# ScalarE writes the mask into PSUM for half of the attention maxima, and the maxima take four banks in turn

## Chip, cores and metric

One Trainium2 chip, all eight cores, each with eight of the 64 batch entries and its own copy of the weights. The metric is the device time of the slowest core in microseconds, from one launch.

## What is computed

A gated cross-attention block followed by a gated mixture of experts, for `x` of 64 x 256 x 256 and a context of 64 x 120 x 256, with 16 heads of 16 channels:

```
kp, qp, vp = (ctx @ Wk + bk), (layernorm(x) @ Wq + bq), (ctx @ Wv + bv)      # 16 heads each
att = einsum(qp, kp) / sqrt(16)
att = where(causal & mask, att, -1e9);  att = softmax(att)
x = x + tanh(g_xattn) * ((att @ vp) @ Wo + bo)
# then: router softmax, top 2 of 16 experts, capacity 32, silu-gated experts of 128 channels
x = x + tanh(g_ffn) * moe(layernorm(x))
```

The softmax needs the largest masked score of every query and head. The kernel computes it from a pass of scores of its own, which is the pass that the change touches.

## The kernel before

Every engine has its own instruction list, written out by hand, and semaphores join them. A core runs its eight entries `b` in a software pipeline: `step(b)` of each engine holds the attention of entry `b`, the inputs and projections of entry `b + 1`, and the attention output, residual and second norm of entry `b - 1`. Entry 0 is loaded and projected ahead of the loop. Behind the loop come the experts, in two groups of four entries, and the gathering of their rows.

The maxima of one entry are eight units, `maxima(b, ...)` on TensorE (L1192). Unit `u` stands for 128 queries (`t = u // 4`) and four heads (`quad = u % 4`). TensorE first writes the mask into a PSUM bank as a product (L1206: a diagonal matrix of 2^30 times `maskneg`, which is 0 or -1, repeated for four heads, 480 columns in bf16, `start=True`), then two products of queries and block-diagonal keys add to it (L1210, 240 columns each). VectorE reduces the bank to four maxima per query (L739). The banks are `ps["max"][u % 2]`, so unit `u` waits for the reduction of unit `u - 2`. GpSimd makes `maskneg` two entries ahead (L350).

TensorE's order in a step is: units 1 and 2 (`u` = 0, 1), turning of the next inputs (L1137), turning of the last entry's heads (L1258), units 3 and 4, key and value projection of the next entry (L1154), units 5 and 6, turning of the last entry's `y` (L1265), first half of the query projection (L1161), units 7 and 8, output projection of the last entry (L1272), turning of the maxima (`shifts`, L1219), second half of the query projection, scores (L1235, L1236) in four banks (`score_banks`, the two score banks and the two maxima banks), then the turning of normed rows (L1282), keys (L1174) and queries (L1188) for what follows, and the values (L1249).

VectorE's order is: units 1 and 2, low half of the inputs (L745), units 3 and 4, reading of `y` (L804, L807), key bias (L755), value bias (L762), units 5 to 8, low half of the keys (L767), residual (L813) with its moments (L697), query bias (L774), norms (L707) and query halves (L781, L789), keys into the block diagonal (L796, L797), norm of the entry after next (L707).

ScalarE's order is: copy of the turned inputs (L495), three load issues, for entries 2 to 5 the high half of normed rows (L561), key split (L500, needs the key bias), copy of turned `y` (L542), copies of the turned maxima (L514), eight exponentials (L519) with the query split (L507) in their midst, and the copies that follow them (L546, L526, L527, L537, L532, L491).

In `Steps`, `upto(name, n)` is the count that a semaphore has once the named step of entry `n` is done.

Of the kernel before, what the change touches and what calls it, by code (L numbers as in the profile page):

```python
# [34 lines left out]
P = 128  # L35
# [36 lines left out]
def build(nc, x, ctx_in, mask, g_x, g_f, Wk, bk, Wq, bq, Wv, bv, Wo, bo, w_r, w_fc, w_gate, w_proj,  # L72
          c_ident, c_upper, c_causal, c_iota, c_first, c_shift, out):
    st = ExitStack()
    with st:
# [6 lines left out]
        def steps(name, names):  # L82
# [111 lines left out]
        ps = {f: [st.enter_context(nc.psum_tensor(f"ps_{f}{j}", [P, 512], F32)) for j in range(2)]  # L194
              for f in ("in", "max", "score", "out")}
        score_banks = ps["score"] + ps["max"]
        rank_bank = (ps["in"][1], ps["score"][0])
        norm_bank = lambda b: ps["in"][0] if b < LAST else ps["out"][0]
        slot_banks = (ps["in"], ps["max"])
# [29 lines left out]
        pe_b = steps("pe_b", " ".join(f"max{u}" for u in range(8)) + " shT0 shT1")  # L229
        dve_b = steps("dve_b", " ".join(f"max{u}" for u in range(8)))  # L230
        act_b = steps("act_b", "shT0 shT1")
        pe_s = steps("pe_s", " ".join(f"s{u}" for u in range(8)))
        act_s = steps("act_s", " ".join(f"e{u}" for u in range(8)))
        pe_d = steps("pe_d", "pv0 pv1 yn0 yn1 yT wo x2T")
# [233 lines left out]
        def _(act):  # L468
# [42 lines left out]
            def shifts(b):  # L511
                for f in range(H // MH):
                    act.wait_ge(pe_b.sem, pe_b.upto(f"shT{f}", b))
                    nc.scalar.copy(shiftT[:, f, :], ps["max"][f][:, 0:T]).then_inc(act_b.sem, 1)  # L514

            def exps(b, units):
                for u in units:
                    act.wait_ge(pe_s.sem, pe_s.upto(f"s{u}", b))
                    nc.scalar.activation(pT[0:S2, 2 * u:2 * u + 2, :], score_banks[u % 4][0:S2, :]  # L519
                                         .rearrange("p (h t) -> p h t", h=2), ACT.Exp).then_inc(act_s.sem, 1)  # L520
# [83 lines left out]
            def step(b):  # L604
                prev, cur, nxt = b >= 1, b < B, b + 1 < B
                if nxt:
                    inputs_turned(b + 1)
                if b == 0:
                    act.wait_ge(shift_in, 16 * len(SHIFT))
                    nc.scalar.copy(shift[:, :, :], staged_shift.rearrange("p (j k) -> p j k", j=MH)).then_inc(act_c.sem, 1)  # L610
                if b + 2 < B:
                    load(b + 2)
                if 2 <= b < GB + 2:
                    high_half(b - 2)
                if nxt:
                    split_k(b + 1)
                if not cur:
                    slots_filled(0, 0)
                if prev:
                    heads_turned(b - 1)  # L620
                if cur:
                    shifts(b)
                    exps(b, range(2))
                if nxt:
                    split_q(b + 1)
                if cur:
                    exps(b, range(2, 4))
                if not cur:
                    for e in range(1, GB):
                        slots_filled(0, e)  # L630
                if cur:
                    exps(b, range(4, 8))
                if prev and cur:
                    norm_turned(b - 1)
                if nxt:
                    turn_k(b + 1)
                if b == GB:
                    logits_out(0)
                if cur:
                    values(b, 0)  # L640
                if nxt:
                    turn_q(b + 1, 0)
                if cur:
                    values(b, 1)
                if nxt:
                    turn_q(b + 1, 1)
                if b + 2 < B:
                    split_context(b + 2)
                if b == GB + 1:
                    exponentials(0)  # L650
# [40 lines left out]
        def _(dve):  # L691
# [41 lines left out]
            def maxima(b, units):  # L733

                s = b % 2
                for u in units:
                    t, quad = divmod(u, 4)
                    dve.wait_ge(pe_b.sem, pe_b.upto(f"max{u}", b))
                    V.tensor_reduce(shiftq[:, s, t, quad // 2, 4 * (quad % 2):4 * (quad % 2) + 4],  # L739
                                    ps["max"][u % 2][:, 0:4 * SP2].rearrange("p (h k) -> p h k", h=4),  # L740
                                    AX, ALU.max).then_inc(dve_b.sem, 1)

            def low_inputs(b):
# [372 lines left out]
        def _(pe):  # L1116
# [75 lines left out]
            def maxima(b, units):  # L1192
# [3 lines left out]
                pe.wait_ge(dve_k.sem, dve_k.upto("kTb", b))  # L1196
                for u in units:
                    t, quad = divmod(u, 4)
                    bank = ps["max"][u % 2]
                    if quad == 0:  # L1200
                        pe.wait_ge(act_a.sem, act_a.upto(f"qT{t}b", b))
                    if u >= 2:
                        pe.wait_ge(dve_b.sem, dve_b.upto(f"max{u - 2}", b))
                    elif b >= 1:
                        pe.wait_ge(act_s.sem, act_s.upto(f"e{6 + u}", b - 1))
                    mm(bank[:, 0:4 * SP2].rearrange("p (h k) -> p h k", h=4), bigident[:, :],  # L1206
                       maskneg[:, s, t, :].unsqueeze(1).broadcast_to([P, 4, SP2]), start=True, stop=False)
                    for p in range(2):
                        g = 2 * quad + p
                        ins = mm(bank[:, p * 2 * SP2:(p + 1) * 2 * SP2], qT[:, g, t * P:(t + 1) * P],  # L1210
                                 kbd[:, HP * g:HP * (g + 1), :].rearrange("p h k -> p (h k)"), start=False, stop=p == 1)
                    ins.then_inc(pe_b.sem, 1)

            def shifts(b):
# [331 lines left out]
```

## Time and profile before

| | us |
|---|---|
| time, median of 3 runs | 267.04 |
| lowest and highest | 266.28, 268.15 |
| profiled execution, its own time | 267.55 |
| span of its slowest core | 265.7 |
| spans of all cores | 258.6 to 265.7 |

The page is of the slowest core, core 3. Times in a timeline are from the start of the span; a row that merges several instructions gives the time from the first's start to the last's end. In square brackets stands the idle time of the engine just before, and what ended it. PE is TensorE's matmul, PEld its weight load. A matmul's end is modelled, so its duration reaches over the next one's start; the pace is read from starts.

### The profile page before, as it was taken

How to read it: one execution, taken by the hardware profiler on the slowest of the kernel's cores; microseconds unless marked ns; L12 is line 12 of the kernel's file. 1: busy time of each engine (PE TensorE's matmuls, PEld its weight loads, DVE VectorE, ACT ScalarE, POOL GpSimd, SP SyncE). 2: the span in 40 equal slices, each digit the busy share in tenths (PEclk: the TensorE clock that was granted, in tenths of full speed). 3: DMA queues.
4: the chain of work that ended last, by engine and by line, in shares of the span. 5: the costliest groups of instructions: out<-in, count | busy, mean ns of one | idle time of the engine just before them, and what ended most of it. 6: DMA issues, size and time to landing. Idle time of an engine off the chain costs nothing. (4 is left out here: it accounts for less than half of the span.)

```text
span 265.7 us, 5276 instructions; the slowest of 8 cores (258.6 to 265.7 us)
## 1 busy us (share of the span) xinstructions
PE 241.9 (91%) x2035; PEld 198.8 (75%) x2035; DVE 206.8 (78%) x471; ACT 130.8 (49%) x263; POOL 97.3 (37%) x143
## 2 busy tenths in 40 slices
PE   5848799989999999999998998999999898996994
PEld 1636688968988978978976986878987577972773
DVE  2298979879899899897899897655678894953755
ACT  2345185386395495485493393474243452144310
POOL 5294444045146246244244030100133088673320
PEclk9976999999999999999999999999999999999799
DMA  6871266443442533002000000000000585226235
GB/s 136 137 179 28 49 169 139 128 122 54 120 131 59 136 109 65 0 0 64 5 0 1 2 0 2 0 2 0 0 2 0 150 164 135 61 57 188 65 99 197
DMA packets 24823, 19.64 MB, mean 74 GB/s; under 512 B 4192, under 2 KB 24032, under 8 KB 24800
## 3 DMA queue, kind: packets, MB, share of 16 engines
q1 hardware_dynamic: 18896, 13.42, 20.3%
q10 hardware_dynamic: 4944, 3.28, 5.9%
q0 software_dynamic: 960, 2.62, 3.9%
q8 instruction: 16, 0.26, 0.4%
q14 instruction: 7, 0.06, 0.1%
HBM read 14.60 MB, written 4.72 MB: 73 GB/s over the span
## 5 line engine op out<-in xcount | busy, mean ns | idle before, releaser
L739 DVE TENSOR_REDUCE shiftq<-ps_max 128x4 fp32r<-128x480 f32 x64 | 39.0, 651 | 5.8 <-PE ps_max L1210 5.7
L1210 PE MATMUL ps_max<-kbd,qT 128*128 128x240 f32 x128 | 33.1, 368 | 0.0
L379 POOL TENSOR_TENSOR veps<-mv,epst 128x2 f32<-128x2 f32 x8 | 1.6, 196 | 72.9 <-DVE mv L702 72.9
L1206 PE MATMUL ps_max<-maskneg,bigident 128*128 128x480 bf16 x64 | 24.4, 382 | 2.5 <-DVE shiftq L739 2.5
L1210 PEld LDWEIGHTS ps_max<-kbd,qT 128*128 128x128 f32 x128 | 25.4, 199 | 1.3 <-issue 0.3
L1387 PE MATMUL ps_out<-wp,hid 128*32 128x256 f32 x256 | 18.6, 414 | 3.9 <-DVE kcat L964 2.0
L519 ACT ACTIVATE work<-ps_score 120x512 f32<-120x512 f32 x32 | 17.6, 612 | 6.6 <-PE ps_score L1236 6.6
L1188 PEld LDWEIGHTS ps_in<-ident_r,qcat 128*128 128x128 f32 x128 | 12.7, 145 | 9.7 <-DVE qcat L789 6.3
L532 ACT CAST qT<-ps_in 128x512 fp32r<-128x512 f32 x32 | 17.5, 605 | 2.4 <-PE ps_in L1188 2.3
L1188 PE MATMUL ps_in<-ident_r,qcat 128*128 128x128 f32 x128 | 15.0, 263 | 3.5 <-DVE qcat L789 3.3
L519 ACT ACTIVATE work<-ps_max 120x512 f32<-120x512 f32 x32 | 17.7, 625 | 0.0
L1387 PEld LDWEIGHTS ps_out<-wp,hid 128*32 128x32 f32 x256 | 8.3, 115 | 12.0 <-ACT xnT L601 2.5
L1249 PE MATMUL ps_out<-work,vext 120*32 120x256 f32 x256 | 16.9, 384 | 0.0
L1235 PE MATMUL ps_score<-qT,kbd 128*120 128x256 f32 x64 | 16.3, 288 | 0.6 <-ACT shiftT L514 0.6
L1235 PE MATMUL ps_max<-qT,kbd 128*120 128x256 f32 x64 | 16.6, 293 | 0.0
L1236 PE MATMUL ps_max<-shiftT,shift 128*120 128x256 f32 x64 | 15.9, 280 | 0.0
L1236 PE MATMUL ps_score<-shiftT,shift 128*120 128x256 f32 x64 | 15.8, 280 | 0.0
L1272 PE MATMUL ps_out<-back_rows,turn_rows 128*128 128x256 f32 x64 | 15.1, 379 | 0.0
L514 ACT CAST shiftT<-ps_max 128x256 fp32r<-128x256 f32 x16 | 5.2, 376 | 19.9 <-PE ps_max L1219 19.9
L500 ACT CAST kcat<-in_rows 120x512 fp32r<-120x512 f32 x8 | 5.0, 620 | 20.3 <-DVE in_rows L755 15.1
L789 DVE SCALAR_TENSOR_TENSOR qcat<-rows_qy,qscale,qcat 128x256 fp32r<-128x256 f32 x32 | 14.3, 506 | 0.0
L707 DVE TENSOR_SCALAR turn_rows<-xin,mv,rstd 128x256 f32<-128x256 f32 x16 | 11.7, 770 | 2.5 <-POOL rstd L360 1.2
(216 smaller groups left out, 670.4 us busy)
## 6 DMA issues: line engine op xcount, KB each, us to landing
wg<-in_L_ffn_w_gate SPq DMA_DIRECT2D x4, 512.0 KB, 5.4
wf<-in_L_ffn_w_fc SPq DMA_DIRECT2D x4, 512.0 KB, 7.2
wp<-in_L_ffn_w_proj SPq DMA_DIRECT2D x4, 512.0 KB, 8.2
xin<-in_x ACTq DMA_DIRECT2D x6, 256.0 KB, 2.9
out<-x SPq DMA_DIRECT2D x5, 256.0 KB
outputs<-staged SPq DMA_DIRECT2D x2, 512.0 KB, 4.5
out<-x ACTq DMA_DIRECT2D x3, 256.0 KB
in_rows<-in_ctx ACTq DMA_DIRECT2D x6, 120.0 KB, 3.8
```

The costliest lines, as they stand in the source:

```text
L519: nc.scalar.activation(pT[0:S2, 2 * u:2 * u + 2, :], score_banks[u % 4][0:S2, :] .rearrange("p (h t) -> p h t", h=2), ACT.Exp).then_inc(ac ...
L532: nc.scalar.copy(qT[:, 4 * f:4 * f + 4, t * P:(t + 1) * P], ps["in"][f][:, :].rearrange("p (g t) -> p g t", g=4)).then_inc(act_a.sem, 1)
L739: V.tensor_reduce(shiftq[:, s, t, quad // 2, 4 * (quad % 2):4 * (quad % 2) + 4], ps["max"][u % 2][:, 0:4 * SP2].rearrange("p (h k) -> p h ...
L789: ins = V.scalar_tensor_tensor(qcat[:, t, :, r, :], heads(qf[:, t, :]), qscale[:, b % 2, t:t + 1], qcat[:, t, :, 0, :], ALU.mult, ALU.subt ...
L1188: ins = tr(ps["in"][f][:, g * P:(g + 1) * P].bitcast(F32R), flat(qcat[:, t])[:, (4 * f + g) * P:(4 * f + g + 1) * P], ident_r[:, :])
L1206: mm(bank[:, 0:4 * SP2].rearrange("p (h k) -> p h k", h=4), bigident[:, :], maskneg[:, s, t, :].unsqueeze(1).broadcast_to([P, 4, SP2]), st ...
L1210: ins = mm(bank[:, p * 2 * SP2:(p + 1) * 2 * SP2], qT[:, g, t * P:(t + 1) * P], kbd[:, HP * g:HP * (g + 1), :].rearrange("p h k -> p (h k) ...
L1235: mm(dst, kbd[:, h, 0:S2], qT[:, u, :], start=True, stop=False)
L1236: ins = mm(dst, shift[:, h % MH, :], shiftT[:, h // MH, :], start=False, stop=True)
L1249: ins = mm(bank[32 * j:32 * (j + 1), (g % 2) * T:(g % 2 + 1) * T], vext[:, b % 2, 4 * g + j, :], pT[0:S2, 4 * g + j, :], start=True, stop= ...
L1272: ins = mm(ps["out"][1][:, t * C:(t + 1) * C], yT[:, c, t * P:(t + 1) * P], wo[:, c, :], start=c == 0, stop=c == CC - 1)
L1387: ins = mm(ps["out"][f][j * CAP:(j + 1) * CAP, (q % 2) * C:(q % 2 + 1) * C], hid[:, e, b * CAP:(b + 1) * CAP], wp[:, e, :], start=True, st ...
```

## The change

For entries 1 to 7, units 5 to 8 (`u` = 4 to 7) lose their mask product. In its place ScalarE writes `maskneg` times 2^30 into the bank, once the unit that used the bank before has been reduced, and the two key products add to what stands there. TensorE's wait for the reduction becomes a wait for that write. The four writes stand in ScalarE's list ahead of the key split. Entry 0 keeps all its mask products, and so do units 1 to 4 of every entry. The maxima of all entries go through the four banks of `score_banks` in turn, so a bank is used again after four units rather than two; units 1 and 2 then wait for the key copies out of the score banks, and units 3 and 4 for the last two exponentials of the entry before.

```
+        masked = lambda b, u: b >= 1 and u >= 4
...
+        act_f = steps("act_f", " ".join(f"mask{u}" for u in range(4, 8)))
...
+            def masks(b, units):
+                for u in units:
+                    act.wait_ge(gps_r.sem, gps_r.upto("maskneg", b))
+                    act.wait_ge(dve_b.sem, dve_b.upto(f"max{u - 4}", b))
+                    nc.scalar.activation(score_banks[u % 4][:, 0:4 * SP2].rearrange("p (h k) -> p h k", h=4),
+                                         maskneg[:, b % 2, u // 4, :].unsqueeze(1).broadcast_to([P, 4, SP2]), ACT.Copy,
+                                         scale=BIG).then_inc(act_f.sem, 1)
...
                 if 2 <= b < GB + 2:
                     high_half(b - 2)
+                if prev and cur:
+                    masks(b, (4, 5, 6, 7))
                 if nxt:
                     split_k(b + 1)
...
                     V.tensor_reduce(shiftq[:, s, t, quad // 2, 4 * (quad % 2):4 * (quad % 2) + 4],
-                                    ps["max"][u % 2][:, 0:4 * SP2].rearrange("p (h k) -> p h k", h=4),
+                                    score_banks[u % 4][:, 0:4 * SP2].rearrange("p (h k) -> p h k", h=4),
...
-                    bank = ps["max"][u % 2]
+                    bank = score_banks[u % 4]
                     if quad == 0:
                         pe.wait_ge(act_a.sem, act_a.upto(f"qT{t}b", b))
-                    if u >= 2:
-                        pe.wait_ge(dve_b.sem, dve_b.upto(f"max{u - 2}", b))
+                    if masked(b, u):
+                        pe.wait_ge(act_f.sem, act_f.upto(f"mask{u}", b - 1))
+                    elif u >= 4:
+                        pe.wait_ge(dve_b.sem, dve_b.upto(f"max{u - 4}", b))
+                    elif u < 2:
+                        pe.wait_ge(act_a.sem, act_a.upto("kTa", b))
                     elif b >= 1:
-                        pe.wait_ge(act_s.sem, act_s.upto(f"e{6 + u}", b - 1))
-                    mm(bank[:, 0:4 * SP2].rearrange("p (h k) -> p h k", h=4), bigident[:, :],
-                       maskneg[:, s, t, :].unsqueeze(1).broadcast_to([P, 4, SP2]), start=True, stop=False)
+                        pe.wait_ge(act_s.sem, act_s.upto(f"e{u + 4}", b - 1))
+                    if not masked(b, u):
+                        mm(bank[:, 0:4 * SP2].rearrange("p (h k) -> p h k", h=4), bigident[:, :],
+                           maskneg[:, s, t, :].unsqueeze(1).broadcast_to([P, 4, SP2]), start=True, stop=False)
                     for p in range(2):
                         g = 2 * quad + p
                         ins = mm(bank[:, p * 2 * SP2:(p + 1) * 2 * SP2], qT[:, g, t * P:(t + 1) * P],
-                                 kbd[:, HP * g:HP * (g + 1), :].rearrange("p h k -> p (h k)"), start=False, stop=p == 1)
+                                 kbd[:, HP * g:HP * (g + 1), :].rearrange("p h k -> p (h k)"), start=False, stop=p == 1,
+                                 skip_group_check=masked(b, u))
```

## Rows read from the trace of the kernel before

**Rows 1.** Page, part 1: busy time of each engine over the span.
```profile
PE 241.9 (91%) x2035; PEld 198.8 (75%) x2035; DVE 206.8 (78%) x471; ACT 130.8 (49%) x263; POOL 97.3 (37%) x143
```

**Rows 2.** Busy time by stretch, entry 3's step: length, PE, PEld, DVE, ACT, POOL, clock.
```profile
80.98:100.16 19.18, 19.14 (x165) 16.47 (x165) 18.03 (x42) 12.41 (x27) 7.93 (x14) 1.00 0.43 105
```

**Rows 3.** Waits over the loop: who for whom, total us, times, longest us.
```profile
ACT kcat L500 <- DVE in_rows L755: 15.1, 6, 4.8
...
DVE shiftq L739 <- PE ps_max L1210: 5.7, 13, 1.4
...
DVE x L813 <- PE ps_out L1272: 3.1, 7, 1.0
...
PE ps_max L1206 <- DVE shiftq L739: 2.5, 4, 1.1
```

**Rows 4.** Timeline, VectorE, entry 3's step: start us, us, then the instruction.
```profile
84.02 1.22 DVE L739 TENSOR_REDUCE shiftq<-ps_max 128x4 fp32r<-128x480 f32 x2
...
85.44 0.76 DVE L807 TENSOR_TENSOR rows_qy<-ps_out,rden 128x256 f32<-128x256 f32 x2
...
86.77 1.21 DVE L739 TENSOR_REDUCE shiftq<-ps_max 128x4 fp32r<-128x480 f32 x2
...
88.32 1.22 DVE L739 TENSOR_REDUCE shiftq<-ps_max 128x4 fp32r<-128x480 f32 x2 [0.33 <-PE ps_max L1210]
...
89.45 0.68 DVE L767 TENSOR_TENSOR kcat<-in_rows,kcat 120x512 fp32r<-120x512 f32 x1
...
90.49 0.75 DVE L813 SCALAR_TENSOR_TENSOR x<-ps_out,tg_x,xb 128x512 f32<-128x512 f32 x1 [0.35 <-PE ps_out L1272]
```

**Rows 5.** Timeline, TensorE, the same stretch of entry 3's step.
```profile
84.26 1.56 PE L1154 MATMUL ps_in<-wkv,cT 128*120 128x512 f32 x6
...
85.65 0.10 PEld L1206 LDWEIGHTS ps_max<-maskneg,bigident 128*128 128x128 bf16 x1 [0.28 <-issue]
...
86.44 0.45 PEld L1265 LDWEIGHTS ps_out<-ident,rows_qy 128*128 128x128 f32 x4
...
86.86 0.77 PEld L1161 LDWEIGHTS ps_in<-wq,xnT 128*128 128x128 f32 x6
...
87.68 0.10 PEld L1206 LDWEIGHTS ps_max<-maskneg,bigident 128*128 128x128 bf16 x1
...
88.12 0.10 PEld L1206 LDWEIGHTS ps_max<-maskneg,bigident 128*128 128x128 bf16 x1
...
88.45 1.59 PEld L1272 LDWEIGHTS ps_out<-back_rows,turn_rows 128*128 128x128 f32 x8
...
90.07 0.53 PEld L1219 LDWEIGHTS ps_max<-ident_r,shiftq 128*128 128x128 f32 x4
```

**Rows 6.** Timeline, ScalarE, entry 3's step.
```profile
84.18 0.62 ACT L561 CAST xh<-xn 128x512 fp32r<-128x512 f32 x1 [0.87 <-POOL cT L365]
...
86.56 0.62 ACT L500 CAST kcat<-in_rows 120x512 fp32r<-120x512 f32 x1 [1.76 <-DVE in_rows L755]
...
87.17 0.59 ACT L542 COPY turn_rows<-ps_out 128x512 f32<-128x512 f32 x1
...
96.99 0.58 ACT L526 CAST kbd<-ps_score 64x480 fp32r<-64x480 f32 x1
...
97.58 0.56 ACT L527 CAST kbd<-ps_score 64x480 fp32r<-64x480 f32 x1
...
98.64 1.08 ACT L532 CAST qT<-ps_in 128x512 fp32r<-128x512 f32 x2
...
99.60 0.62 ACT L537 COPY yu<-ps_out 128x512 f32<-128x512 f32 x1
```

**Rows 7.** Timeline, entries 6 and 7.
```profile
148.86 1.22 DVE L739 TENSOR_REDUCE shiftq<-ps_max 128x4 fp32r<-128x480 f32 x2 [0.40 <-PE ps_max L1210]
...
166.63 0.59 ACT L542 COPY turn_rows<-ps_out 128x512 f32<-128x512 f32 x1 [4.89 <-PE ps_out L1265]
...
167.50 1.89 PE L1272 MATMUL ps_out<-back_rows,turn_rows 128*128 128x256 f32 x8
```

## The prediction

> **What bounds the kernel now.** I read the page first. TensorE is busy for 91% of the span and VectorE for 78% [rows 1]; such shares run over stages with different limits, so they only say where to look. The maxima stand in the loop over the eight entries, from about 22 to 170 us, so I read the loop step by step. In the step of entry 3, 19.18 us long, matmuls fill all of it, VectorE is busy for 18.03 us, ScalarE for 12.41 us, and the granted clock is 1.00, that is 2.4 GHz [rows 2]. Two engines are full; the question is which of them can go faster, and what it waits for.
>
> The list of waits over the loop answers half of it [rows 3]. VectorE waits for key products 13 times, 5.7 us, and for the output projection ahead of the residual 7 times, 3.1 us. TensorE waits only 2.5 us for a maximum to be read. So VectorE's idle time is mostly TensorE being late, in the half of the step that the change touches. ScalarE is idle for 15.1 us ahead of the key split alone.
>
> The other half is the order of time in one step. VectorE runs without a gap from units 3 and 4 through the reading of y and both biases to units 5 and 6, waits 0.33 us for unit 7, reduces units 7 and 8 until 89.54, splits the keys until 90.13, and waits 0.35 us for the residual [rows 4]. TensorE in the same stretch: the key/value projection from 84.26, units 5 and 6 from 85.65, the turning of y from 86.44, half of the query projection from 86.86, units 7 and 8 from 87.68 and 88.12, the output projection from 88.45, the shifts from 90.07 [rows 5]. I call the chain that sets the end "TensorE up to the shifts": the residual (and all that VectorE does behind it) and the shifts (and with them scores, exponentials and all of ScalarE's second half) both hang on the time at which the output projection gets done. If that comes earlier, both chains move together.
>
> **What is removed.** 28 mask products: units 5 to 8 of entries 1 to 7. Ends of products are modelled and overlap, so I go by starts: a unit of mask and two key products goes from start to start in 0.44 us (87.68 to 88.12) [rows 5]. Two bounds of the mask's part: the six 512-column products of the key/value projection take 84.26 to 85.65, 0.23 us each, so 480 columns are worth 0.22 us; the six 256-column products of the query projection, each with its weights to load, take 86.86 to 87.68, at most 0.137 us each, so two key products alone need up to 0.27 us and the mask's part is 0.17 us [rows 5]. I take 0.20 us, in the middle. Taking all 28 at 0.20 us gives 5.6 us, the ceiling for TensorE alone.
>
> The Trainium skill's page "TensorE: Matmul & The Clock Gate", section "Back-to-back issue gap", gives about 131 ns for a 512-column product in a stream of weight loads and matmuls; by it a mask product is worth 0.13 us and the ceiling 3.6 us. This case's trace has 0.23 us per 512 columns, so the measurement decides and the sum stays with 0.20; what the lower figure would do is a rival below.
>
> **How much of it reaches the chain.** Step of entry 3:
> - Units 5 and 6 would end 0.40 us earlier, but the turning of y waits for VectorE, which ends y at 86.20 [rows 4]. The turning starts at about 86.26 in place of 86.44: 0.18 us.
> - Units 7 and 8: 0.40 us more, less some 0.06 us, since at a restart behind a wait a 128-column weight load stands exposed where the mask's short one stood. The output projection starts about 0.52 us earlier, near 87.95.
> - VectorE: unit 7 is there when unit 6 is done (the 0.33 us of waiting goes), the key split ends at 89.80, and the residual starts at 90.49 less 0.52, near 89.97. The 0.35 us of waiting shrinks to 0.17. The gain is 0.52 us on VectorE too; its floor is set by its two waits, 0.68 us.
>
> **What is added.** Four ScalarE writes per entry, placed behind the high half and ahead of the key split. The trace of before has no ScalarE write into PSUM, nor one from a bf16 source. Nearest rows: copies of 128x512 follow each other at 0.48 us (98.64 to 99.60 for two), and of 64x480 into the block diagonal at 0.59 us (96.99 to 97.58) [rows 6]. Below: 0.48. Above: 0.59. I take 0.48, since the shape (all partitions, one run of whole rows) is that of the first. The Trainium skill's page "ScalarE: Activation LUTs", section "What ACT_TABLE_LOAD costs", has 186 ns plus 0.833 ns per element and an overlap of 93 ns, an estimate of 0.49 us here, so it leans to the first as well.
>
> Queued behind the masks are the key split (L500) and the copy of turned y (L542), and for that copy waits the output projection. From 84.80, when the high half ends, four writes at 0.48 end at 86.72 or, with the last one's tail, 86.80; the key split, ready at 86.52, then ends at 87.40; the copy of y ends at 87.95, at most. The output projection needs it at 87.95: hidden, with nothing to spare. Cover: the 1.76 us that ScalarE idles there [rows 6]. At 0.59 us per write the copy ends at 88.35 and the projection gains 0.2 us in place of 0.52. The masks' own readers are in time: masks 1 to 4 need units 1 to 4 reduced (85.24 at the latest), mask 5 is done at 85.3 for a product at 85.65, mask 7 at 86.3 for one at 87.5.
>
> **What moves.** Four banks in turn for the maxima: units 3 and 4 no longer wait for units 1 and 2, and units 1 and 2 use the score banks. The waits that this can take away are 2.5 us in 4 places [rows 3]; in entry 6 VectorE is late and the projection next on TensorE waits for VectorE anyway, so nothing. For entry 0, which keeps its masks, I count 0.2 us. The new waits (key copies, exponentials 7 and 8 of the entry before) ended before TensorE comes there: nothing. No DMA moves; ScalarE's load issues stand ahead of the masks as before.
>
> **The sum.** Entries 1 to 5: 5 x 0.52 = 2.6 us. Entry 6, where VectorE waits 0.40 us [rows 7] and no high half stands ahead of the masks: 0.6. Entry 7: the output projection, at 167.50, waits next for the copy of y, done at 167.22 [rows 7]: 0.25. Entry 0: 0.2. Together 3.65 us. Nothing behind the loop changes, and it begins with what the last entry hands on, so the gain stays. The profiled execution took 267.55 us (span 265.7 and 1.9 around it), so 263.9; it lies 0.5 above the median of the runs, 267.04, so the forecast is 263.4.
>
> **Rivals.**
> - ScalarE is late: the write costs 0.59. For: the two 64x480 copies show no overlap. Against: all 128x512 copies do. Entries 2 to 5, where the high half stands ahead, gain 0.2 in place of 0.52: 1.3 less, 264.7.
> - The product is worth 0.13 us, as weights that loaded behind its columns come to stand alone. Per step 0.18 + 0.26 - 0.06 = 0.38, in all about 2.9: 264.1. For: six weight loads of the query projection take 0.77 us, 0.13 each, while 240 columns at 0.23 per 512 take 0.11 [rows 5], so loads may set the pace of the bare pair. Against: even so the pair needs 0.27 and 0.17 us are left.
> - VectorE is the limit and gives nothing back: it has 0.68 us of waits in a step of 19.18, and if reads of y or biases slip by what the waits lose, the time stays within half a us: 266.6. Against: all its work there hangs on TensorE or on itself, and both are earlier.
> - Slower: one mechanism, the masks hold up the copy of turned y. The place is ScalarE's queue at entries 2 to 5; from 0.64 per write the copy ends at 88.5, the start of today, and from 0.74 the four steps lose more than the 1.6 us that entries 0, 1, 6 and 7 gain. The dearest copy in the rows lasts 0.62 alone [rows 6]. At 1.0 us per write the projection starts 1.4 us late, four times: +5.7, less those 1.6: 271.
> - All 0.2 us of all 28 products arrive: 261.5.
>
> That the change doesn't do what it says is open in one sense only: if the products overwrote the written mask, the time would be the same.
>
> **How the numbers follow.** Forecast 0.50, ScalarE late 0.20, product worth less 0.12, nothing given back 0.10, slower 0.05, all arrives 0.03. The predicted time is 263.4. From 261.8 to 265.9 holds the forecast, the first two rivals and the top case. About 1% is what a measurement can tell here, so the bounds are 264.4 and 269.7. Below 264.4 lie nearly all of the forecast, two thirds of the second rival, two fifths of the first and the last case: 0.67; above 269.7, or near it, the slower case: 0.05; within: 0.28.
>
> **What would show it.** From unit 7 to unit 8 TensorE's start to start falls from 0.44 to 0.22 to 0.27. ScalarE shows 28 writes to the banks, following at 0.48, and its wait ahead of the key split shrinks. VectorE's wait for units 7 falls from 0.33 to under 0.1, and that for the residual to under 0.2. A step like that of entry 3 takes 18.7 in place of 19.18. I would be wrong if the output projection started right behind the copy of y, much after unit 8, or if VectorE showed a new wait in its second half.

## The result, and the profile after

| | before | changed |
|---|---|---|
| time, median, us (17 runs each, taken in turn) | 268.15 | 265.22 |
| ratio of the undisturbed runs, 95% interval | | 0.9896 (0.9870 to 0.9923) |
| profiled execution, its own time, us | 267.55 | 264.62 |
| span of its slowest core (core 3 in both) | 265.7 | 262.8 |

The changed kernel is 1.0% faster, 2.8 us of 267.5. Forecast were 3.65 us, and the interval of the ratio reaches from 2.1 to 3.5, so the gain is a little smaller than forecast. The ratio put on the 267.04 that the forecast started from gives 264.3, where 263.4 was said. In some executions the cores of one die run longer at a lower clock; ratios and mean spans leave those out ("undisturbed" are the others).

The same stretch of entry 3's step, TensorE, from the timeline of the changed kernel. L1228 are the key products (L1210 before), L1284 the turning of `y`, L1291 the output projection, L1238 the shifts. The step begins at 78.71, where it began at 80.98 before.

```profile
81.88 1.22 PEld L1167 LDWEIGHTS ps_in<-wkv,cT 128*120 128x120 f32 x6
83.15 0.70 PEld L1228 LDWEIGHTS ps_score<-kbd,qT 128*128 128x128 f32 x4
83.97 0.42 PEld L1284 LDWEIGHTS ps_out<-ident,rows_qy 128*128 128x128 f32 x4
84.36 0.78 PEld L1174 LDWEIGHTS ps_in<-wq,xnT 128*128 128x128 f32 x6
85.06 0.53 PEld L1228 LDWEIGHTS ps_max<-kbd,qT 128*128 128x128 f32 x4
85.56 1.59 PEld L1291 LDWEIGHTS ps_out<-back_rows,turn_rows 128*128 128x128 f32 x8
87.17 0.53 PEld L1238 LDWEIGHTS ps_max<-ident_r,shiftq 128*128 128x128 f32 x4
```

Counted from the start of the step, by these weight loads: the turning of `y` starts at 5.26 (before 5.46 [rows 5]), units 7 and 8 at 6.35 (6.70), the output projection at 6.85 (7.47). A load can start while the product ahead of it still runs, so what a unit costs is read from the starts of the products. Before:

```profile
86.53 0.60 PE L1265 MATMUL ps_out<-ident,rows_qy 128*128 128x128 f32 x4
86.89 0.95 PE L1161 MATMUL ps_in<-wq,xnT 128*128 128x256 f32 x6
87.68 0.38 PE L1206 MATMUL ps_max<-maskneg,bigident 128*128 128x480 bf16 x1
...
88.12 0.38 PE L1206 MATMUL ps_max<-maskneg,bigident 128*128 128x480 bf16 x1
...
88.56 1.89 PE L1272 MATMUL ps_out<-back_rows,turn_rows 128*128 128x256 f32 x8
```

And changed:

```profile
83.98 0.66 PE L1284 MATMUL ps_out<-ident,rows_qy 128*128 128x128 f32 x4
84.39 0.95 PE L1174 MATMUL ps_in<-wq,xnT 128*128 128x256 f32 x6
85.18 0.60 PE L1228 MATMUL ps_max<-kbd,qT 128*128 128x240 f32 x4
85.62 1.93 PE L1291 MATMUL ps_out<-back_rows,turn_rows 128*128 128x256 f32 x8
```

Units 7 and 8 took 0.88 us together and take 0.44: a mask product was worth 0.22 us. The turning of `y` took 0.36 us to the query projection and takes 0.41, since TensorE now restarts there behind a wait. ScalarE and VectorE in the same stretch:

```profile
81.91 0.62 ACT L572 CAST xh<-xn 128x512 fp32r<-128x512 f32 x1 [0.87 <-POOL cT L367]
82.43 1.06 ACT L523 ACTIVATE ps_score<-maskneg 128x480 f32<-128x480 bf16 x2
83.43 1.05 ACT L523 ACTIVATE ps_max<-maskneg 128x480 f32<-128x480 bf16 x2
84.42 0.61 ACT L502 CAST kcat<-in_rows 120x512 fp32r<-120x512 f32 x1
84.93 0.57 ACT L553 COPY turn_rows<-ps_out 128x512 f32<-128x512 f32 x1
```

```profile
83.16 0.76 DVE L820 TENSOR_TENSOR rows_qy<-ps_out,rden 128x256 f32<-128x256 f32 x2
...
84.50 1.21 DVE L752 TENSOR_REDUCE shiftq<-ps_score 128x4 fp32r<-128x480 f32 x2
85.63 1.21 DVE L752 TENSOR_REDUCE shiftq<-ps_max 128x4 fp32r<-128x480 f32 x2
86.76 0.68 DVE L780 TENSOR_TENSOR kcat<-in_rows,kcat 120x512 fp32r<-120x512 f32 x1
87.59 0.75 DVE L826 SCALAR_TENSOR_TENSOR x<-ps_out,tg_x,xb 128x512 f32<-128x512 f32 x1 [0.15 <-PE ps_out L1291]
```

The four writes (L523) follow each other at 0.50 us, the key split and the copy of turned `y` stand right behind, and that copy ends at 85.50, 0.06 us ahead of the projection's first load. VectorE has lost its wait for unit 7 (0.33 us [rows 4]), and its wait for the residual went from 0.35 to 0.15. The whole step, length first, then PE, PEld, DVE, ACT:

```profile
78.71:97.26 18.55, 18.53 (x160) 16.11 (x159) 17.93 (x42) 14.20 (x31) 7.91 (x14) 1.00 0.41 109
```

18.55 us in place of 19.18 [rows 2], with VectorE as busy as before and ScalarE 1.8 us busier.

**Step by step on all eight cores.** The spans of cores differ by several us in one execution, but the steps of the loop do not. Times from one copy of turned inputs to the next, medians of eight cores (they agree within 0.05 us except in entry 1), and the last one from there to the copies of entry 7's turned maxima, computed from the timelines of each core:

```
entry            0      1      2      3      4      5    6 and 7     sum
before        18.52  20.15  19.14  19.17  20.60  19.20   27.87    144.65
changed       18.23  19.52  18.55  18.55  19.99  18.59   27.01    140.44
gain           0.29   0.63   0.59   0.62   0.61   0.61    0.86      4.21
```

(The sum of the changed kernel is that of a core that keeps its full clock.) Such a core gains 4.2 us up to there, more than forecast, while the slowest core gains 2.8. Core 3 of the changed kernel shows where part of it goes: its last figure is 28.4 rather than 27.0. Stretches of entry 7 on that core (the clock is the third figure from the end):

```profile
160.00:162.00 2.00, 0.92 (x8) 0.92 (x8) 2.00 (x7) 0.97 (x3) 0.00 (x0) 1.00 0.00 0
162.00:164.00 2.00, 1.77 (x7) 1.35 (x6) 1.28 (x3) 0.36 (x1) 0.00 (x0) 0.73 0.03 8
164.00:166.00 2.00, 2.00 (x9) 1.53 (x7) 0.24 (x1) 0.03 (x1) 0.00 (x0) 0.50 0.00 0
166.00:168.00 2.00, 1.52 (x13) 1.33 (x13) 1.51 (x6) 1.18 (x4) 0.26 (x2) 0.91 0.00 0
```

And TensorE's timeline there:

```profile
159.09 0.61 PE L1228 MATMUL ps_score<-kbd,qT 128*128 128x240 f32 x4
161.08 0.66 PE L1284 MATMUL ps_out<-ident,rows_qy 128*128 128x128 f32 x4 [1.38 <-DVE rows_qy L820]
161.50 0.69 PE L1228 MATMUL ps_max<-kbd,qT 128*128 128x240 f32 x4
162.41 3.31 PE L1291 MATMUL ps_out<-back_rows,turn_rows 128*128 128x256 f32 x8 [0.23 <-ACT turn_rows L553]
165.16 1.03 PE L1238 MATMUL ps_max<-ident_r,shiftq 128*128 128x128 f32 x4
```

In entry 7 nothing stands between unit 6 and the turning of `y` on TensorE. Units 5 and 6 are over early, TensorE idles 1.38 us for VectorE, then the granted clock drops to 0.50 (1.2 GHz), and the output projection takes 2.75 us to the shifts rather than 1.54 (167.50 [rows 7] to 169.04 before). This was the first surprise, and theory A below. For this core it settles the difference: 4.2 us less 1.4, while its time up to the first turned inputs (0.7 less) and behind the loop (0.6 more) cancel.

### The profile page after: what moved, and what is told of

It reads as the page before. It is cut to its first block and busy times, and to the rows that moved or that the text cites. A ratio compares the mean times of both kernels' runs of the same rounds, so it can differ in the third digit from the quotient of the medians.

```text
span 262.8 us, 5277 instructions; the slowest of 8 cores (254.5 to 262.8 us)
## 1 busy us (share of the span) xinstructions
PE 238.0 (91%) x2007; PEld 196.9 (75%) x2007; DVE 204.3 (78%) x471; ACT 144.4 (55%) x291; POOL 96.4 (37%) x143
## 5 line engine op out<-in xcount | busy, mean ns | idle before, releaser
L752 DVE TENSOR_REDUCE shiftq<-ps_score 128x4 fp32r<-128x480 f32 x32 | 19.5, 649 | 2.3 <-PE ps_score L1228 2.2
L1406 PE MATMUL ps_out<-wp,hid 128*32 128x256 f32 x256 | 17.3, 397 | 3.7 <-DVE kcat L977 2.0
L752 DVE TENSOR_REDUCE shiftq<-ps_max 128x4 fp32r<-128x480 f32 x32 | 19.4, 648 | 1.1 <-PE ps_max L1228 1.1
L1201 PEld LDWEIGHTS ps_in<-ident_r,qcat 128*128 128x128 f32 x128 | 12.1, 140 | 8.8 <-DVE qcat L802 5.4
L1291 PE MATMUL ps_out<-back_rows,turn_rows 128*128 128x256 f32 x64 | 16.7, 408 | 0.2 <-ACT turn_rows L553 0.2
L1201 PE MATMUL ps_in<-ident_r,qcat 128*128 128x128 f32 x128 | 14.3, 253 | 2.7 <-DVE qcat L802 2.3
L1228 PE MATMUL ps_score<-kbd,qT 128*128 128x240 f32 x64 | 14.3, 340 | 0.0
L1291 PEld LDWEIGHTS ps_out<-back_rows,turn_rows 128*128 128x128 f32 x64 | 12.3, 201 | 2.0 <-ACT turn_rows L553 0.4
L1228 PE MATMUL ps_max<-kbd,qT 128*128 128x240 f32 x64 | 13.3, 324 | 0.0
```

Of the source, the lines that this page charges most:

```text
L1201: ins = tr(ps["in"][f][:, g * P:(g + 1) * P].bitcast(F32R), flat(qcat[:, t])[:, (4 * f + g) * P:(4 * f + g + 1) * P], ident_r[:, :])
L1291: ins = mm(ps["out"][1][:, t * C:(t + 1) * C], yT[:, c, t * P:(t + 1) * P], wo[:, c, :], start=c == 0, stop=c == CC - 1)
L1406: ins = mm(ps["out"][f][j * CAP:(j + 1) * CAP, (q % 2) * C:(q % 2 + 1) * C], hid[:, e, b * CAP:(b + 1) * CAP], wp[:, e, :], start=True, st ...
```

## Experiments

All edits are to the changed kernel. "Mean span" is the mean over the eight cores and the undisturbed runs ("runs" is their number), against the kernel before in the same comparison; its standard error is 0.2 to 0.3 us except where given, so it tells finer than the slowest core does. "Step" is entry 3's, median of eight cores; "steps" is what all steps up to the turned maxima of entry 7 change by, summed as in the table above.

```
kernel          step   steps   ratio to before, interval   runs   mean span, us
before         19.17
again          18.56   -4.2   0.9870 (0.9781 to 0.9958)     3    -3.0
after_beside   18.56   -4.2   0.9872 (0.9819 to 0.9925)     5    -3.7 +- 0.4
banks_only     19.16   -0.4   1.0006 (0.9968 to 1.0044)     8     0.0
units78        18.73   -3.0   0.9913 (0.9882 to 0.9943)     8    -2.2
two_banks      20.45   +9.9   1.0418 (1.0344 to 1.0493)     3   +11.1
mask_twice     20.97   +8.3   1.0359 (1.0250 to 1.0468)     2    +9.3 +- 0.9
masks_early    18.51   -4.4   0.9895 (0.9864 to 0.9926)    10    -3.5
last_plain     18.55   -4.2   0.9908 (0.9873 to 0.9943)     7    -3.7
no_mask14      18.55   -5.3   0.9885 (0.9837 to 0.9932)     5    -4.6
bare_early     18.43   -5.8   0.9764 (0.9727 to 0.9802)     4    -5.7
vector_less    18.34   -5.3   0.9869 (0.9818 to 0.9920)     3    -4.3
early_last     18.51   -4.4   0.9832 (0.9794 to 0.9870)     6    -4.4 +- 0.3
```

### Which part of the change brings the gain

**Four banks alone.**

```
-        masked = lambda b, u: b >= 1 and u >= 4
+        masked = lambda b, u: False
...
-                if prev and cur:
-                    masks(b, (4, 5, 6, 7))
```

> Four banks in turn for the maxima, all mask products left on TensorE. My account: the 2.5 us that TensorE waited for reductions in four places goes, but what follows waits for VectorE anyway: 0 to 0.3 us, ratio 0.998 to 1.000, the step of entry 3 stays 19.2 us. Rival (half of the gain comes from the banks): ratio 0.994 or less.

Entry 0 gets its 0.3 us and entries 6 and 7 get 0.1, entries 1 to 5 stay at 20.16, 19.15, 19.16, 20.61 and 19.21, and the ratio is 1.0006. The banks bring next to nothing by themselves.

**Units 7 and 8 alone.**

```
-        masked = lambda b, u: b >= 1 and u >= 4
+        masked = lambda b, u: b >= 1 and u >= 6
...
-                    masks(b, (4, 5, 6, 7))
+                    masks(b, (6, 7))
```

> Only units 7 and 8 of entries 1 to 7 get their mask from ScalarE, units 5 and 6 keep the product. My account (the turning of y waits for VectorE at 86.2 whatever units 5 and 6 cost, so these bring only 0.18 us of a step's 0.52 to 0.6): the step of entry 3 takes 18.75 us, two thirds of the gain in the loop stay, ratio 0.991 to 0.993. Rival (each of the four products brings 0.15 us): half stays, 18.87 us. ScalarE's copy of turned y then ends well before unit 8, so if the changed kernel was held by that copy, more than two thirds stay.

18.73 against 19.17: 0.44 of 0.62 us stay, 70%, and 3.0 of 4.2 us over all steps. Two of the four products bring more than two thirds, as the turning of `y` waits for VectorE whatever units 5 and 6 cost.

**ScalarE's masks with two banks.**

```
-                    act.wait_ge(dve_b.sem, dve_b.upto(f"max{u - 4}", b))
-                    nc.scalar.activation(score_banks[u % 4][:, 0:4 * SP2]...
+                    act.wait_ge(dve_b.sem, dve_b.upto(f"max{u - 2}", b))
+                    nc.scalar.activation(ps["max"][u % 2][:, 0:4 * SP2]...
...
-                    bank = score_banks[u % 4]
+                    bank = ps["max"][u % 2]
```

TensorE's waits and VectorE's reads go back to the two banks as well.

> The masks come from ScalarE as in the change, but the maxima keep their two banks. The write for unit 7 must then wait until unit 5 is reduced (4.5 us later than unit 3), and behind it in ScalarE's queue stand the key split and the copy of turned y. The step of entry 3: unit 7's write starts near the end of unit 5's reduction, about 6.5 us into the step, unit 8's at 7.1, key split and copy of y end near 8.8, the output projection 1.3 us later than in the kernel before: step 20 to 20.5 us, ratio 1.02 to 1.03. Rival (the banks are a detail): within 0.3 us per step of the changed kernel, 18.8.

The step is 20.45 us, as expected; the ratio, 1.042, is beyond the 1.02 to 1.03 expected, in part because of the clock in entry 7 (below). ScalarE and TensorE of core 0 in entry 3's step, which begins at 83.17:

```profile
89.71 1.14 ACT L523 ACTIVATE ps_max<-maskneg 128x480 f32<-128x480 bf16 x2 [1.60 <-DVE shiftq L752]
90.78 0.60 ACT L502 CAST kcat<-in_rows 120x512 fp32r<-120x512 f32 x1
91.29 0.57 ACT L553 COPY turn_rows<-ps_out 128x512 f32<-128x512 f32 x1
```

```profile
91.92 1.16 PEld L1289 LDWEIGHTS ps_out<-back_rows,turn_rows 128*128 128x128 f32 x6 [0.72 <-ACT turn_rows L553]
```

The writes for units 7 and 8 wait 1.60 us for unit 5's reduction, in front of the copy of `y`; the projection starts 8.75 us into the step, 1.28 later than before. The banks, worth nothing alone, are what lets the writes stand early in ScalarE's queue: with two banks the same idea costs 4%.

### Whether ScalarE's queue holds the chain

**Each mask written twice**, the slower rival of the prediction made real.

```
-        act_f = steps("act_f", " ".join(f"mask{u}" for u in range(4, 8)))
+        act_f = steps("act_f", " ".join(f"pre{u} mask{u}" for u in range(4, 8)))
...
+                    for n in range(2):
+                        if n:
+                            act.wait_ge(act_f.sem, act_f.upto(f"pre{u}", b - 1))
-                    nc.scalar.activation(...).then_inc(act_f.sem, 1)
+                        nc.scalar.activation(...).then_inc(act_f.sem, 1)
```

> Each of the 28 masks is written twice by ScalarE, the second write behind the end of the first, so a mask costs some 1.1 to 1.2 us of ScalarE rather than 0.50. By the slower rival of the prediction: at entries 2 to 5 the four writes end near 4.6 us after the high half rather than 2.0, the key split and the copy of turned y come 2.6 us later, and the output projection with them; the step of entry 3 takes 18.55 plus 2.3 to 2.6, near 21.0, entries 1 and 6 lose 0.5 to 2, in all 10 to 13 us slower than the changed kernel, ratio 1.03 to 1.04. If ScalarE had slack behind its masks, less.

Core 0, entry 3's step, begun at 83.42:

```profile
87.15 2.27 ACT L526 ACTIVATE ps_score<-maskneg 128x480 f32<-128x480 bf16 x4
89.36 2.26 ACT L526 ACTIVATE ps_max<-maskneg 128x480 f32<-128x480 bf16 x4
91.56 0.60 ACT L502 CAST kcat<-in_rows 120x512 fp32r<-120x512 f32 x1
92.07 0.58 ACT L556 COPY turn_rows<-ps_out 128x512 f32<-128x512 f32 x1
```

A mask costs 1.10 us instead of 0.50, the copy of `y` comes 2.4 us later and the step is 2.4 us longer, 20.97. What ScalarE loses above 0.50 us per mask goes into the step in full. So the slower rival had the right place, and the price of a write decides. It was too mild: the step of entry 1, which it counted among the gains, is 1.4 us longer than in the kernel before.

**The first two writes ahead of ScalarE's loads.**

```
+                if prev and cur:
+                    masks(b, (4, 5))
                 if b + 2 < B:
                     load(b + 2)
                 if 2 <= b < GB + 2:
                     high_half(b - 2)
                 if prev and cur:
-                    masks(b, (4, 5, 6, 7))
+                    masks(b, (6, 7))
```

> The writes for units 5 and 6 go ahead of ScalarE's load issues and the high half, where ScalarE idles 0.87 us waiting for a load's slot; those for units 7 and 8 stay. It tests whether ScalarE's queue holds the output projection back: in the changed kernel the copy of turned y ends within 0.1 us of the projection's first weight load. If ScalarE holds it: the copy ends 0.3 us or more earlier but the projection at most 0.05 us, as unit 8 ends at about the same time; the step of entry 3 stays 18.5 to 18.55. If the loads issued later cost something, POOL's wait for the mask's load grows from 2.8 by up to 1 us and still ends before the residual: nothing. So within 0.3 us of the changed kernel either way; over 0.5 us faster would mean that ScalarE was the limit.

The step is 18.51, no cost of the later loads shows, the whole stays where it was. So in the changed kernel ScalarE's queue was level with the rest, not behind it.

### What bounds the changed kernel

**No mask at all in units 1 to 4.**

```
+                    bare = b >= 1 and u < 4
-                    if not masked(b, u):
+                    if not masked(b, u) and not bare:
...
-                                 ..., start=False, stop=p == 1,
-                                 skip_group_check=masked(b, u))
+                                 ..., start=bare and p == 0, stop=p == 1,
+                                 skip_group_check=masked(b, u) or bare)
```

> The changed kernel with the mask left out altogether in units 1 to 4 of entries 1 to 7: 28 more products gone and nothing in their place, so the maxima of those units are taken over unmasked scores. Theory: VectorE is now the bound, busy 18.0 of 18.55 us in the step of entry 3, its two remaining waits being 0.17 and 0.15 us; then TensorE's further 0.8 us per step brings at most 0.3, the step takes 18.25 to 18.5 us, total 0 to 2 us below the changed kernel. Rival (TensorE still sets the pace): 0.6 to 0.8 us per step, 4 to 5 us in all. With more idle time on TensorE the clock may fall in more places, which would show as products at half pace.

Another four products per entry gone, and entry 3's step is 18.55 as before that; only the steps of entries 0, 1 and 4 give 0.3 us each. The forecast of 18.25 to 18.5 was too hopeful, but the rival is out. In the step the projection's load started at 86.99, and the copy of `y` had ended at 86.94, so this could be ScalarE's queue.

**The same, with the first two writes early.**

> The mask left out altogether in units 1 to 4 of entries 1 to 7, and the writes for units 5 and 6 ahead of ScalarE's loads. With 28 more products gone and ScalarE's queue in place, the output projection started right when the copy of turned y ended (86.99 after 86.94), and the step of entry 3 stayed 18.55. Theory V (VectorE is the bound, ScalarE's queue hid it by chance at the same place): with the queue cleared the step is 18.5 us, as in the changed kernel with early writes, 18.51. Theory S (ScalarE's queue is the bound behind TensorE): the step falls to 18.2 or less.

18.43: ScalarE's queue had held back 0.1 us, no more. VectorE, core 3, in the same step:

```profile
80.62 1.22 DVE L754 TENSOR_REDUCE shiftq<-ps_score 128x4 fp32r<-128x480 f32 x2
82.02 0.69 DVE L760 TENSOR_TENSOR xnT<-ps_in,xnT 128x512 fp32r<-128x512 f32 x1 [0.18 <-ACT xnT L497]
82.62 1.21 DVE L754 TENSOR_REDUCE shiftq<-ps_max 128x4 fp32r<-128x480 f32 x2
...
86.50 1.21 DVE L754 TENSOR_REDUCE shiftq<-ps_max 128x4 fp32r<-128x480 f32 x2
87.62 0.68 DVE L782 TENSOR_TENSOR kcat<-in_rows,kcat 120x512 fp32r<-120x512 f32 x1
88.42 0.75 DVE L828 SCALAR_TENSOR_TENSOR x<-ps_out,tg_x,xb 128x512 f32<-128x512 f32 x1
```

One wait of 0.18 us is left in the whole step, and it follows from VectorE itself: the norm's end releases the turning of inputs, its copy, and then this instruction.

**VectorE's norm of the second row tile left out.**

```
-            def normed(src, mv_, rs_, dst):
-                for t in range(TT):
+            def normed(src, mv_, rs_, dst, tiles=range(TT)):
+                for t in tiles:
...
+                normed(xin[:, b % 2], mv, rstd, xn, range(TT) if b < 2 else range(1))...
```

> The changed kernel with the second of the two norm instructions of the inputs left out for entries 2 to 7 (those rows keep old values): VectorE has 0.9 us less per step at its end, where it also runs into the next step. Theory V (VectorE is the bound now): the step of entry 3 falls from 18.55 to between 17.8 and 18.2 us, until ScalarE's second half holds it. If TensorE or ScalarE were the bound: 18.4 to 18.55.

The step falls, where taking work from TensorE had moved it by 0.0 to 0.1: VectorE does bound it. But by 0.22 us, not by 0.35 to 0.75. The steps of entries 0, 1 and 4 show the reverse: nothing from this edit, and 0.3 us each from `no_mask14`. The instruction left out had added only 0.6 us behind its twin (1.22 for one, 1.81 for both), and VectorE now waits for TensorE:

```profile
79.91 1.21 DVE L720 TENSOR_SCALAR turn_rows<-xin,mv,rstd 128x256 f32<-128x256 f32 x1
81.42 1.22 DVE L752 TENSOR_REDUCE shiftq<-ps_score 128x4 fp32r<-128x480 f32 x2 [0.30 <-PE ps_score L1228]
82.91 0.69 DVE L758 TENSOR_TENSOR xnT<-ps_in,xnT 128x512 fp32r<-128x512 f32 x1 [0.27 <-ACT xnT L497]
```

Three engines stand within 0.2 us of each other in a step of 18.5.

The timeline shows one more thing about VectorE, which no run tried. In the changed kernel the first norm instruction starts while GpSimd makes the low half of the normed rows:

```profile
77.60 1.29 POOL L388 TENSOR_TENSOR xl<-xn,xh 128x512 fp32r<-128x512 f32 x1
77.82 1.81 DVE L720 TENSOR_SCALAR turn_rows<-xin,mv,rstd 128x256 f32<-128x256 f32 x2
```

The first of the two takes 1.22 us here and ends 0.15 us behind GpSimd's instruction. On the same core it takes 0.51 and 0.52 us at 39.58 and 59.74, where GpSimd makes no low half. That would be 0.7 us of the engine that bounds the step, if GpSimd is the cause; `vector_less`, in which 0.6 us less work brought 0.22, suggests how little of it can arrive before another engine holds the step.

### The clock in entry 7

**The changed kernel beside the others.**

> The changed kernel as it is, beside the three others on one chip. The loop's step of entry 3 is 18.5 to 18.6 us, against 19.18 before, and the ratio to the kernel before 0.987 to 0.992. Theory A (the gain of the loop, some 0.6 us per entry, is partly eaten in entry 7, where TensorE runs ahead of VectorE, sits idle and comes back at half clock): on some cores the granted clock falls to 0.5 near 160 us, and the eight products of the output projection then take over 2.5 us rather than 1.55; cores without that fall show 5 to 6 us less than before. Theory B (the clock in entry 7 was a single accident): all cores at 1.00 there.

One core, core 2, shows the half clock in entry 7 and reaches the turned maxima at 28.5 us; the other seven do so at 27.0, at full clock. So it was not a single accident. That cores without the fall show 5 to 6 us less than before did not come true: the mean span is 3.0 less.

**Entry 7 with its products on TensorE.**

```
-        masked = lambda b, u: b >= 1 and u >= 4
+        masked = lambda b, u: 1 <= b < LAST and u >= 4
...
-                if prev and cur:
+                if prev and nxt:
                     masks(b, (4, 5, 6, 7))
```

> Entries 1 to 6 as in the change, entry 7 with its mask products on TensorE again (four banks stay). Theory A: TensorE keeps busy where it sat idle for 1.4 us, no core's clock falls near 160 us, and the kernel is 0.3 to 1.5 us faster than the changed one, ratio to before about 0.985. Theory B: entry 7 loses the 0.25 us that I had counted for it and nothing else moves: 0.2 to 0.3 us slower than the changed one, ratio about 0.991.

None of the eight cores shows the half clock in entry 7 here. TensorE's idle time ahead of the turning of `y` is 0.95 us here, 1.38 there. The loop did not lose the 0.25 us that theory B said: entry 7 reaches the turned maxima at 27.0 on all cores, so ScalarE's writes bring nothing in entry 7 at all. The ratio, 0.9908, is the one that theory B named, and not the 0.985 of theory A; by the slowest core the two kernels can't be told apart. By mean span it is 0.7 us faster than its partner (-3.7 and -3.0, three runs), but only 0.2 faster than `masks_early` (-3.5), which has the same idle time as the changed kernel. So what the edit is worth isn't shown.

**Once more, with the best version.** `early_last` is `masks_early` and `last_plain` together.

> The changed kernel again, as the partner on this chip for the three others. Theory A (TensorE idles 1.4 us in entry 7 behind its quick units 5 and 6, and on some cores the clock falls): of the eight cores zero to three show the half clock 24 to 30 us behind the last turned inputs, and with it 1.4 us more up to the copies of the turned maxima (28.4 rather than 27.0 us); two of sixteen did so far. Theory B (an accident of those two): zero of eight.

> Both small improvements together: the writes for units 5 and 6 ahead of ScalarE's load issues, and entry 7 with its products on TensorE. It would be the best version if the parts add: step of entry 3 18.51 us, copies of the turned maxima of entry 7 at 27.0 us on all eight cores with the clock at 1.00, mean core span 0.2 to 0.8 us below the changed kernel. Theory B: mean core span within 0.2 us of it.

Three of eight cores of the changed kernel fell, and reach the turned maxima at 28.4 to 28.7 us instead of 27.0. Core 0:

```profile
159.00:161.00 2.00, 1.10 (x8) 0.91 (x8) 2.00 (x7) 0.96 (x2) 0.00 (x0) 1.00 0.00 0
161.00:163.00 2.00, 1.79 (x5) 1.44 (x6) 1.08 (x2) 0.16 (x1) 0.00 (x0) 0.60 0.03 8
163.00:165.00 2.00, 2.00 (x9) 1.53 (x7) 0.12 (x1) 0.00 (x0) 0.00 (x0) 0.54 0.00 0
```

All records of this place in entry 7, one per core and profile, by the idle time of TensorE ahead of the turning of `y`:

```
idle time, us   kernels                                                   half clock
0.35 to 0.95    before, banks_only, units78, last_plain, early_last       0 of 40
1.02            mask_twice                                                2 of 8
1.07 and 0.66   two_banks (in two places)                                 6 of 8
1.38            the changed kernel, three times                           5 of 24
1.38            masks_early, vector_less                                  0 of 16
1.60            no_mask14, bare_early                                     0 of 16
```

So the fall came only where TensorE had idled for more than 1 us, which fits theory A, but it doesn't grow with that time: behind 1.60 us no core of sixteen fell. And 3 us after the last turned inputs TensorE idles 1.38 us in nine of the profiles, with no fall in 72 records; where it idles 1.80 us there (`no_mask14`, `bare_early`), 2 of 16 fell. The idle time alone is not the condition, and what else belongs to it stays open.

`early_last` is the fastest version that computes everything: 0.9832, and 0.6 us of mean span below its partner, with an error of 0.45. The intervals of the two ratios overlap, so that it beats the changed kernel is likely and not shown. 0.2 us of it stand in the steps, from the early writes.

## Why the prediction was right, and where it wasn't

- **What binds.** Right: two chains hang on the output projection. It starts 0.62 us earlier in the step, the step is 0.63 shorter.
- **The price of a mask product.** Taken 0.20, measured 0.22: two units went from 0.88 to 0.44 us. The rival with 0.13 is out. The Trainium skill's 131 ns per 512-column product (page "TensorE: Matmul & The Clock Gate", section "Back-to-back issue gap") doesn't agree with this trace, in which even the mask's 480 columns took 0.22 us.
- **The turning of `y` holds back units 5 and 6.** Forecast 0.18, measured 0.20 by the weight loads, and `units78` shows the split.
- **The output projection.** 0.52 was taken, 0.62 came by the weight loads (0.67 by the products). The restart does cost its 0.06 us: the turning takes 0.41 us instead of 0.36, in all eight cores. But the prediction counted it twice. Its 0.18 us for the turning compares two load starts, and before, that load ran 0.09 us ahead of its product; by products the turning starts 0.28 us earlier. So the sum is 0.28 - 0.05 + 0.44 rather than 0.18 - 0.06 + 0.40. Over five entries this is most of the difference between 3.65 and 4.21.
- **ScalarE's write.** Taken 0.48, bounds 0.48 and 0.59, measured 0.50, so the first rival is out. Its cover was as thin as said: the copy of `y` ends 0.06 us ahead of the projection. `mask_twice` shows the slower rival working.
- **The banks.** Forecast nothing but 0.2 in entry 0; 0.29, and 0.1 in entries 6 and 7 (`banks_only`). `two_banks` adds what I had not said, that without them the change loses.
- **Entries 6 and 7.** 0.85 forecast, 0.86 measured. But `last_plain` shows that the share I gave to ScalarE's writes in entry 7 (0.25 us) isn't due to them: the same 27.0 comes without them. The agreement of 0.85 and 0.86 is luck.
- **Behind the loop nothing changes, so the gain stays.** This is the step that failed: 4.2 us in the steps became 2.8 in the result. I had looked at TensorE's idle time only as a thing to be filled, and not asked what it does to the clock. In entry 7 units 5 and 6 are over sooner, TensorE idles 1.38 us, and in the three profiles of the changed kernel 5 of 24 cores then lose 1.4 to 1.7 us. In one profile that core set the result. In another the slowest core fell too, but one at full clock was only 0.3 us faster, and in the third the core that fell was not the slowest.
- **The time.** 263.4 was close because two misses point opposite ways: the steps gave 0.6 us more than the sum, and the whole 1.4 less than the steps. That part is luck.
- **VectorE as the limit.** The prediction had it as a rival in which the time would not move. It is the limit, but only from 18.5 us on.

What stays open is the rest between 4.2 us in the steps and 3.0 to 3.7 in mean span. The half clock in entry 7 gives 0.3 us of it (5 of 24 at 1.5). It isn't the main part: `last_plain` (4.2 and 3.7), `masks_early` (4.4 and 3.5) and `units78` (3.0 and 2.2), where no core fell in entry 7 of the profile, come short as well, and so does `banks_only` (0.4 and 0.0), while `early_last` (4.4 and 4.4) doesn't. The parts of a span outside the steps vary more than this: over all profiles, 22.6 to 28.1 us up to the first turned inputs, and 90.4 to 100.2 us behind the last steps. Behind the loop the half clock shows too, some 100 us after the last turned inputs in kernels of both kinds, and some 77 to 81 us after them in 7 of 96 core records of the changed kernel and its variants (`banks_only` apart) and in none of the sixteen of the kernel before and `banks_only`. At that rate one of the sixteen would be expected, so this can be chance.

Open, too, is what the forecast set aside, whether the products add to the written mask or overwrite it. A softmax comes out the same whichever number is subtracted, as long as the exponentials stay in range, so neither the times nor the result tell.

## What to carry to other kernels

Read a step in order of time, find the instruction that two chains hang on, and cost an edit by how much earlier that one starts: of 0.86 us taken from TensorE in a step 0.62 arrived, and which part would not was in the timeline. Compare starts of the same kind, loads with loads or products with products. Work given to a less busy engine is free only while the queue behind it stays covered: here 0.50 us per write was free, and in `mask_twice` each further 0.1 us cost 0.4 us per step. And where an engine is made to run ahead of the one that bounds it, look at its clock behind the idle time: here it fell on some cores, though the runs don't say on which condition.

## What the runs showed of the hardware

- A ScalarE write of 128x480 from bf16 into a PSUM bank lasts 0.57 us, and such writes follow each other at 0.50 us.
- A unit of two 240-column products with their weight loads takes 0.22 us from start to start; a 480-column product in front of it adds 0.22. Four products of 128 columns take 0.36 us to the next one's start in a stream, and 0.41 behind a wait.
- TensorE's granted clock fell from 2.4 to 1.2 GHz in entry 7 behind an idle time of 1.38 us in 5 of 40 records, behind 1.02 us in 2 of 8, behind 1.07 and 0.66 us close together in 6 of 8, and in none of 16 behind 1.60 us and none of 40 where it was 0.95 us or less. It cost 1.1 to 1.7 us each time.
- A norm instruction of VectorE on 128x256 took 1.22 us where GpSimd's 1.29 us instruction ran beside its start, and 0.52 us in steps without that one; that the one causes the other was not tried. The pair took 1.81 us, and the first alone, in `vector_less`, 1.22.
